# Set-up of an LSTM and GRU kernel: input transfers in another order and on other queues, and the transpositions of x moved behind the recurrent products of steps 1 and 2

## The edit

The first group of x comes on ScalarE's queue into a tile of its own, b_cols on GpSimd's queue, and Wx heads the queue of SyncE. The rest of x comes in one transfer in which each partition takes eight successive time steps of one batch row; a transposing matmul then takes one step offset for all (block, batch) pairs, and the copies into X2 are strided. The GRU biases are issued ahead of x, and the U weights behind GpSimd's scaling of b. Ahead of step 0 only its own 32 columns are multiplied by Wx; the 96 others follow behind the gates of step 0. The transpositions and the C products stand behind the recurrent products of steps 1 and 2, the formation of V and the seeds of the GRU banks move along, and three filler products fall away.

```diff
     BUSY = 4
-    x_groups = x.rearrange("b (q t) d -> q t b d", t=TG)
+    x_group0 = x.rearrange("b (q t) d -> q t b d", t=TG)[0]
+    x_blocks = x.rearrange("b (a s) d -> (b a) (s d)", s=2 * TG)
     out_groups = out.rearrange("b (q t) d -> q t b d", t=TG)
...
         ident = sb("ident", [P, P])
-        x_rows = sb("x_rows", [P, Q, D])
+        x0_rows = sb("x0_rows", [P, D])
+        x_rows = sb("x_rows", [P, 2 * TG * D])
         cond_rows = sb("cond_rows", [N, D])
...
         cond_ps = y_ps
-        xT_ps = [r_ps[0], hz_ps[0], hz_ps[1]]
-        XT_GROUPS = [(0, 1), (1, 4), (4, Q)]
+        xT_ps = [r_ps[0], hz_ps[1], y_ps]
         V_COLS = P
...
             return 0.5 if g < 3 else 1.0
+        X2_ODD = X2[:, :].rearrange("p (a h w) -> p a h w", h=2, w=P)[:, :, 1, :]
+        X2_EVEN = X2[:, :].rearrange("p (a h w) -> p a h w", h=2, w=P)[:, :, 0, :]
+        def xT_groups(i):
+            return xT_ps[i][:, :].rearrange("p (s b a) -> p a s b", s=TG, b=N)
+        def as_groups(X_):
+            return X_.rearrange("p a (s b) -> p a s b", b=N)
+        X2_COPIES = ((X2[:, 0:P], xT_ps[0][:, 0:P]),
+                     (as_groups(X2_ODD[:, 0:1, :])[:, 0], xT_groups(1)[:, 0]),
+                     (as_groups(X2_ODD[:, 1:4, :]), xT_groups(1)[:, 1:4]),
+                     (as_groups(X2_EVEN[:, 1:4, :]), xT_groups(2)[:, 1:4]))
+        X2_TRANSPOSES = (1, 2, 2, 3)
+        X2_FIRST_USE = {0: 1, 2: 2, 4: 4}
         def run_slots(slot):
...
         def _(sp):
-            sp.dma_start(x_rows[:, 0, :], x_groups[0]).then_inc(x0_in, 16)
             sp.dma_start(Wx_raw[:, :], Wx).then_inc(wx_in, 16)
             sp.dma_start(Wh_raw[:, :], Wh).then_inc(wh_in, 16)
-            for j in range(TG):
-                sp.dma_start(x_rows[j * N:(j + 1) * N, 1:Q, :],
-                             x.rearrange("b (q t) d -> t b q d", t=TG)[j, :, 1:Q, :]).then_inc(x_in, 16)
+            for j, w in enumerate((b_r, b_z, b_h)):
+                sp.dma_start(gb[:, j:j + 1], w.rearrange("(d a) -> d a", a=1)).then_inc(gb_in, 16)
+            sp.dma_start(x_rows[:, :], x_blocks).then_inc(x_in, 16)
             for j, w in enumerate((C_r, C_z, C)):
                 sp.dma_start(gC[:, j, :], w).then_inc(gc_in, 16)
-            for j, w in enumerate((b_r, b_z, b_h)):
-                sp.dma_start(gb[:, j:j + 1], w.rearrange("(d a) -> d a", a=1)).then_inc(gb_in, 16)
             for j, w in enumerate((W_r, W_z, W)):
...
         def _(pool):
+            pool.dma_start(b_cols[:, :], b.rearrange("(g d) -> d g", g=NG),
+                           allow_slow_non_contiguous=True).then_inc(b_in, 16)
             nc.gpsimd.memset(ident[:, :], 0.0).then_inc(ident_zero, 1)
...
                                     base=0, pattern=[[-1, P]], channel_multiplier=1).then_inc(ident_ready, 1)
-            for j, w in enumerate((U_r, U_z, U)):
-                pool.dma_start(gU_raw[:, j, :], w).then_inc(gu_in, 16)
             pool.wait_ge(b_in, 16)
...
                                         gate_scale(g), None, ALU.mult).then_inc(b_ready, 1)
+            for j, w in enumerate((U_r, U_z, U)):
+                pool.dma_start(gU_raw[:, j, :], w).then_inc(gu_in, 16)
             def slot(t):
...
                     pool.wait_ge(h_ready, 2 * p + 2)
-                    for i, (first, _) in enumerate(XT_GROUPS):
-                        if p == first * TG // 2:
-                            pool.wait_ge(x2_ready, i + 1)
+                    if p in X2_FIRST_USE:
+                        pool.wait_ge(x2_ready, X2_FIRST_USE[p])
                     if p >= 2:
...
         def _(act):
-            act.dma_start(b_cols[:, :], b.rearrange("(g d) -> d g", g=NG),
-                          allow_slow_non_contiguous=True).then_inc(b_in, 16)
+            act.dma_start(x0_rows[:, :], x_group0).then_inc(x0_in, 16)
             act.dma_start(cond_rows[:, :], cond).then_inc(cond_in, 16)
...
                                ).then_inc(o_seeded, 1)
-            def seed_gru(p):
+            def seed_hz(p):
                 nc.scalar.copy(hz_ps[p % 2][:, 0:4 * N], V_hz[:, :, :, :].rearrange("p t g n -> p (t g n)")
                                ).then_inc(gru_seeded, 1)
+            def seed_r(p):
                 nc.scalar.copy(r_ps[p % 2][:, 0:2 * N], V_r[:, :, :].rearrange("p t n -> p (t n)")
...
             def x2_copy(i):
-                a, e = XT_GROUPS[i]
-                act.wait_ge(xT_ready, i + 1)
-                nc.scalar.mul(X2[:, a * P:e * P], xT_ps[i][:, 0:(e - a) * P], 2.0).then_inc(x2_ready, 1)
+                dst, src = X2_COPIES[i]
+                act.wait_ge(xT_ready, X2_TRANSPOSES[i])
+                nc.scalar.mul(dst, src, 2.0).then_inc(x2_ready, 1)
             def slot(t):
...
                     x2_copy(0)
-                    x2_copy(1)
                     act.wait_ge(b_ready, NG)
...
                 if t == 1:
+                    x2_copy(1)
+                    act.wait_ge(v_ready, 3)
+                    act.wait_ge(opened, 5)
+                    seed_hz(0)
+                    seed_r(0)
+                if t == 2:
+                    act.wait_ge(opened, 6)
+                    seed_r(1)
                     x2_copy(2)
-                    act.wait_ge(v_ready, 3)
-                    act.wait_ge(opened, 6)
-                    seed_gru(0)
-                if t == 2:
+                if t == 3:
                     act.wait_ge(opened, 7)
-                if t % 2 == 0 and 2 <= t < T:
-                    if t >= 4:
-                        act.wait_ge(hh_ready, t - 2)
-                    seed_gru(t // 2)
+                    seed_hz(1)
+                    x2_copy(3)
+                if t % 2 == 0 and 4 <= t < T:
+                    act.wait_ge(hh_ready, t - 2)
+                    seed_hz(t // 2)
+                    seed_r(t // 2)
                 if t % TG == TG - 1 and t // TG + 2 < Q:
...
                     stt(g_cols(g), An[:, gb_, :], -0.5, Pz[:, gb_, :], ALU.mult, ALU.add).then_inc(g_ready, 1)
-                if t == 0:
+                if t == 1:
                     v_setup()
-                if t == 1:
                     dve.wait_ge(gw_in, 48)
...
                     nc.vector.tensor_scalar(gW[:, 2, :], gW_raw[:, 2, :], 0.5, None, ALU.mult).then_inc(gw_ready, 1)
+                if t == 2:
                     dve.wait_ge(gu_in, 48)
...
             def x_transpose(i):
-                a, e = XT_GROUPS[i]
-                pe.wait_ge(x0_in if i == 0 else x_in, 16 if i == 0 else 16 * TG)
-                for q in range(a, e):
-                    last = mm_first(xT_ps[i][:, (q - a) * P:(q - a + 1) * P], x_rows[:, q, :], ident[:, :])
+                for s_ in range(TG):
+                    c = ((2 - i) * TG + s_) * D
+                    last = mm_first(xT_ps[i][:, s_ * P:(s_ + 1) * P], x_rows[:, c:c + D], ident[:, :])
                 last.then_inc(xT_ready, 1)
...
             pe.wait_ge(ident_ready, 1)
-            x_transpose(0)
-            keep_busy(2)
+            pe.wait_ge(x0_in, 16)
+            mm_first(xT_ps[0][:, 0:P], x0_rows[:, :], ident[:, :]).then_inc(xT_ready, 1)
             pe.wait_ge(cond_in, 16)
...
             for g in range(NG):
-                mm(gate_cols(0, g), Wx_raw[:, g * P:(g + 1) * P], x_half[:, :] if g < 3 else x_first[:, :])
+                mm(gate_cols(0, g)[:, 0, :], Wx_raw[:, g * P:(g + 1) * P], (x_half if g < 3 else x_first)[:, 0:N])
             pe.wait_ge(condT_ready, 2)
...
                     mm(gate_cols(0, O)[:, 0, :], Wh_raw[:, O * P:(O + 1) * P], condT_half[:, :]).then_inc(o_pre, 1)
+                    pe.wait_ge(gates_ready, 1)
+                    for gate in (*IFG, O):
+                        if gate == O:
+                            pe.wait_ge(o_ready, 1)
+                        mm(gate_cols(0, gate)[:, 1:TG, :], Wx_raw[:, gate * P:(gate + 1) * P],
+                           (x_half if gate < 3 else x_first)[:, N:TG * N])
                 elif t < T:
...
                     recurrent(t, O).then_inc(o_pre, 1)
-                if t == 0:
+                if t == 1:
+                    pe.wait_ge(x_in, 16)
                     x_transpose(1)
+                    pe.wait_ge(x2_ready, 1)
+                    open_bank(r_ps[0], 2 * N)
+                    open_bank(hz_ps[0], 4 * N)
+                    open_bank(r_ps[1], 2 * N)
                     pe.wait_ge(gc_in, 48)
...
                     last.then_inc(v_ps_ready, 1)
-                    keep_busy(1)
-                if t == 1:
+                if t == 2:
+                    pe.wait_ge(v_ready, 3)
                     x_transpose(2)
-                    pe.wait_ge(x2_ready, 2)
-                    open_bank(r_ps[0], 2 * N)
-                    open_bank(r_ps[1], 2 * N)
-                    open_bank(hz_ps[0], 4 * N)
-                if t == 2:
+                if t == 3:
                     pe.wait_ge(x2_ready, 3)
...
                     y_x1(k - 1)
-                if s_ == 1 and k + 1 < Q:
```

(4 more changed lines are left out.)

## The computation

```python
# LSTM, first h = cond, first c = 0
a = x[:, t] @ Wx + b + h @ Wh
i, f, o = sigmoid(a[:, :128]), sigmoid(a[:, 128:256]), sigmoid(a[:, 256:384])
g = tanh(a[:, 384:])
c = f * c + i * g
h = o * tanh(c)
x1 = x + h_of_every_step
# GRU over x1, first h = 0; vz = cond @ C_z + b_z, vr and vh alike
z = sigmoid(x1[:, t] @ W_z + h @ U_z + vz)
r = sigmoid(x1[:, t] @ W_r + h @ U_r + vr)
hh = tanh(x1[:, t] @ W + (r * h) @ U + vh)
h = (1 - z) * h + z * hh
out = x1 + h_of_every_step
```

## The kernel as it stood

| | us |
|---|---|
| median of 3 runs | 79.45 |
| profiled execution | 79.26 |
| its span in the profile | 77.2 |
| PE busy | 66.2 (86%) |
| DVE busy | 45.8 (59%) |
| ACT busy | 44.9 (58%) |
| POOL busy | 9.8 (13%) |

### Profiler output for the unedited kernel

One profiled execution on the slowest core, in us unless ns is written; L12 is line 12 of the kernel. 1 busy time (PEld: TensorE's weight loads), 2 busy tenths in 40 slices (PEclk: granted clock), 3 DMA queues, 4 the chain that ended last, 5 costly groups with the idle time before them and its releaser, 6 DMA issues.

```text
span 77.2 us, 3689 instructions
## 1 busy us (share of the span) xinstructions
PE 66.2 (86%) x1480; PEld 54.8 (71%) x1480; DVE 45.8 (59%) x251; ACT 44.9 (58%) x245; POOL 9.8 (13%) x29
## 2 busy tenths in 40 slices
PE   5999199987999899899979997899799979797820
PEld 2247198776988798789878987798789877765410
DVE  0362338566667666776676667566766676674420
ACT  0622367577578757875777586758674847472300
POOL 4990001010101010101010101010101001010000
PEclk9999999999999999999999999999999999999999
DMA  0799900000000100010001000100010001000101
GB/s 0 180 293 202 167 26 0 0 8 0 8 8 0 34 8 0 0 42 0 0 8 34 8 0 0 42 8 0 8 34 0 8 0 34 0 8 2 32 0 34
DMA packets 4419, 2.40 MB, mean 31 GB/s; under 512 B 1252, under 2 KB 4100, under 8 KB 4404
## 3 DMA queue, kind: packets, MB, share of 16 engines
q1 hardware_dynamic: 3732, 1.97, 10.9%
q0 software_dynamic: 96, 0.20, 1.0%
q10 hardware_dynamic: 576, 0.02, 0.4%
HBM read 1.66 MB, written 0.52 MB: 28 GB/s over the span
## 4 chain that ended last, share of the span: by engine, by line
PE 68%; DMA 7%; ACT 6%; DVE 6%; SPq 4%; issue 4%
PE lstm_ps L465 21%; PE hz_ps L465 20%; PE r_ps L465 14%; DMA x_rows<-in_x_dram 7%; PE o_ps L465 6%; DVE RH L363 4%; PE y_ps L465 3%; ACT tr L317 3%; PE hz_ps L472 2%; PE y_ps L472 2%; SPq L215 2%; DVE vu L363 1%; ACT gates L309 1%; ACT hh L333 1%; SPq L211 1%
## 5 line engine op out<-in xcount | busy, mean ns | idle before, releaser
L465 PE MATMUL lstm_ps<-H,Wh_s 128*64 128x32 f32 x372 | 16.4, 224 | 0.0
L465 PEld LDWEIGHTS lstm_ps<-H,Wh_s 128*64 128x64 f32 x372 | 13.4, 137 | 0.5 <-DVE H L363 0.2
L465 PE MATMUL hz_ps<-RH,gU 128*64 128x32 f32 x124 | 9.6, 230 | 4.6 <-DVE RH L363 4.1
L465 PEld LDWEIGHTS hz_ps<-RH,gU 128*64 128x64 f32 x124 | 6.5, 134 | 9.2 <-DVE RH L363 7.7
L363 DVE SCALAR_TENSOR_TENSOR Pz<-tz,hh 128x32 f32<-128x32 f32 x32 | 6.2, 192 | 11.1 <-ACT hh L333 11.1
L259 POOL TENSOR_TENSOR X<-X,H 128x64 f32<-128x64 f32 x16 | 5.1, 319 | 58.6 <-DVE H L363 34.5
L333 ACT ACTIVATE hh<-hz_ps 128x32 f32<-128x32 f32 x32 | 6.3, 197 | 10.1 <-PE hz_ps L465 9.4
L309 ACT ACTIVATE gates<-lstm_ps 128x96 f32<-128x96 f32 x32 | 8.0, 250 | 4.9 <-PE lstm_ps L465 4.8
L363 DVE SCALAR_TENSOR_TENSOR vu<-gates 128x64 f32<-128x64 f32 x32 | 7.2, 226 | 4.4 <-ACT gates L309 2.6
L465 PE MATMUL hz_ps<-G,gU 128*64 128x32 f32 x124 | 9.5, 228 | 0.0
L317 ACT ACTIVATE tr<-r_ps 128x32 f32<-128x32 f32 x31 | 6.1, 197 | 5.6 <-PE r_ps L465 5.2
(11 more groups left out here) (87 smaller groups left out, 120.5 us busy)
## 6 DMA issues: line engine op xcount, KB each, us to landing
out_dram<-y_rows SPq DMA_DIRECT2D x8, 64.0 KB
x_rows<-in_x_dram SPq DMA_DIRECT2D x4, 112.0 KB, 4.7
Wx_raw<-in_L_cond_Wx_dram SPq DMA_DIRECT2D x1, 256.0 KB, 3.1
Wh_raw<-in_L_cond_Wh_dram SPq DMA_DIRECT2D x1, 256.0 KB, 4.9
x_rows<-in_x_dram SPq DMA_DIRECT2D x1, 64.0 KB
gU_raw<-in_L_cond_U_r_dram POOLq DMA_DIRECT2D x1, 64.0 KB, 3.8
gU_raw<-in_L_cond_U_z_dram POOLq DMA_DIRECT2D x1, 64.0 KB, 4.4
gU_raw<-in_L_cond_U_dram POOLq DMA_DIRECT2D x1, 64.0 KB, 5.1
```

What stands on the lines that cost most here:

```text
L465: last = nc.tensor.matmul(out_[c:c + STRIP], lhsT[:, c:c + STRIP], rhs, start=False, stop=False, skip_group_check=True)
```

## Forecast, written ahead of the run

The recurrence was taken to bind each step to the one before, so earlier gates of steps 2 and 3 carry to the end. 0.6 + 1.7 - 1.0 - 0.3 = 1.0 us gained, giving 78.4 us, range 77.4 to 79.6.

## Timing with the edit

New time over old: 1.032, so slower.

The changed kernel takes 82.09 us (median of 4 runs, 81.42 to 82.57) against 80.17 us for the kernel before (4 runs, 79.41 to 80.99). The ratio is 1.032, with a 95% interval of 1.022 to 1.043: slower by 3.2%. It is taken over fast executions alone, without the two of the kernel before that took 80.9 and 81.0 us, which is why it is more than that of the two medians. The profiled execution took 81.71 us with a span of 79.8 us, 2.6 us more than before. The mean granted clock of TensorE fell from 1.00 to 0.956.

A forecast was written before the change was run, and what follows sets the result against it.

The forecast's parts named there:

- an earlier start: Before step 0: with Wx and Wh heading their queue and only 32 columns multiplied first, the first gates come 0.6 us sooner.
- the fillers taken out: TensorE's set-up stretch: dropped filler products, together with fewer transfers, were said to return little; no figure in the sum.
- The wait for x between steps 0 and 1: Gates of step 0 to 1: an excess of 1.76 us, transpositions and C products included, moves away; 1.7 us gained.
- What is given back in steps 1 and 2: Moved transpositions, C products, V and seeds delay later gates: 1.0 us lost in step 1, about 0.3 more in step 2.
- The other side: Start: b_cols on GpSimd's queue lands 3 us later, first products start near 7.2, time near 80.2 us; no separate chance.

## Afterwards

### Why the prediction was wrong

The prediction was 78.4 us, in a range of 77.4 to 79.6, with a chance of 0.06 for a slow-down over 2%. Measured were 82.09 us, 3.2% slower. Two terms of its sum failed: the 0.6 us for an earlier start, which came out as 0.03 since other inputs landed later, and the fillers taken out, put at next to nothing, where the low clock that followed cost about 2.5 us.

- **Main cause: the early inputs on their new queues.** The change put the first group of x, with cond behind it, on ScalarE's queue, and b_cols on GpSimd's. On one chip the changed kernel took 81.95 us (80.30 to 82.64), with both transfers back on their old queues and all else of the change kept 78.70 us (78.15 to 79.73; 78.71 in an earlier set of runs): the move of these inputs cost 3.25 us, more than the whole slow-down. Which of queue and issue order made them late was not tried. With only the x group back it took 80.93 us, with only b_cols back 82.03 us, so neither alone does it: in the first of these traces TensorE waited 0.87 us for the seeds from b_cols, in the second 1.61 us for x.
- **The start: wrong.** I took 0.6 us off the first gates because Wx and Wh were issued sooner, and treated the other inputs as being there in time. The first gates came at 7.55 rather than 7.58 us. The seeds from b_cols began at 5.37 us (3.11 before), the first x transposition at 5.30 (4.24 before), that of cond at 6.16 (5.61 before). With both transfers back the first gates came at 7.24 us in one trace, and at 7.79 in another one in which the first x group itself landed 0.5 us later.
- **The clock: left out of the sum, and nearly all of the loss in the traces.** The change also took out three filler products, matmuls without a use that keep TensorE at work; I called that of little worth. TensorE was idle or nearly so from 4.1 to 6.5 us but for two short transpositions, and the granted clock then stood at 0.50 (1.2 GHz) from about 8 to 11.4 us, and once more from 21.6 to 25.0. With three fillers put in and nothing else, the trace has neither. There step 1 takes 1.95 us rather than 2.41, step 2 2.61 rather than 3.39 and step 7 1.90 rather than 3.20: 0.46 + 0.78 + 1.30 = 2.54 us, about the whole difference of 2.59 us between the traces of before and after. With both transfers back and no filler, half rate did not vanish, but it ended by 9.5 us (9.9 in the second trace) and did not come again. The Trainium skill, "TensorE: Matmul & The Clock Gate", section "What's actually happening", says that "the default state is throttled, and activity releases the throttle". The trace with the transfers back agrees: TensorE started at half rate, was busy from 5.5 us on, and was at full rate by 9.5.
- **The wait for x between steps 0 and 1: right.** I took 1.7 us off the stretch of 3.62 us between the gates of steps 0 and 1, as the twelve transpositions that waited for x moved away. At full clock, with the fillers put in, it is 1.95 us, a gain of 1.67.
- **What is given back in steps 1 and 2: right in kind, too small in sum.** Behind the recurrent products of steps 1 and 2 the moved transpositions and C products lengthen those steps; I counted 1.0 us between the gates of steps 1 and 2 and 0.3 us in the next. At full clock they are 2.61 - 1.86 = 0.75 us and 2.34 - 1.95 = 0.39 us. Missed was the step from 3 to 4, which takes 2.40 us rather than 1.86 in every kernel with this new placement. The gain of 1.67 and the cost of 0.75 + 0.39 + 0.54 = 1.68 cancel: from the first gates on, the placement is worth nothing in the traces at full clock. The quickest executions on one chip say a little more, 78.15 us with both transfers back against 79.01 for the kernel before; the two profiled ones with both back took 79.07 and 79.73 us, so no trace shows where that lies. That 78.70 lies near the forecast of 78.4 does not bear the sum out.

The missed 0.54 us is ScalarE's, in the timeline of the changed kernel:

```profile
16.96 0.54 PE L490 MATMUL lstm_ps<-H,Wh_s 128*64 128x32 f32 x12
...
17.11 0.27 ACT L301 COPY hz_ps<-V_hz 128x128 f32<-128x128 f32 x1
...
17.31 0.49 ACT L320 ACTIVATE X<-y_ps 128x384 f32<-128x384 f32 x1
...
17.68 0.49 ACT L291 COPY lstm_ps<-b_ifg 128x384 f32<-128x384 f32 x1
...
18.09 0.26 ACT L327 ACTIVATE gates<-lstm_ps 128x96 f32<-128x96 f32 x1
```

The gate products end at 17.50, but ScalarE first seeds a GRU bank, copies the last part of X2 (0.49 us, new in this slot) and seeds the next LSTM bank, and reads the gates at 18.09.

- **The other side: the right transfer, the wrong price.** The rival that I named was b_cols landing late on GpSimd's queue, which would end at 80.2 us. It came 2.3 us late, not 3. That it would be joined by the x group and the clock I did not see.

Three things stay open. The first is the second low stretch. It came in three of the eight traces with the new placement: the changed kernel once of twice, the one with only b_cols back, and the one with both back and the fillers in. It was in neither of the two traces with the old placement. In the step from 4 to 5 TensorE then waits 0.76 us (0.40 in the kernel before), which makes a link plausible; but the traces without the second stretch have the same wait, and no run tells it apart from chance.

The second is how much of the medians is clock. Of the executions that were not profiled only the mean granted clock and the span are on record. The mean is 0.948 to 0.978 in seven of the eight executions of the changed kernel and 0.993 or more in all eight with both transfers back, which fits the account. But it is 0.975 to 0.978 in six of fourteen executions of the kernel before as well (80.7 to 82.1 us), so the old order is not free of a low clock, and the mean can miss one at the start.

The third is why the start differs. Up to 4.1 us TensorE's products are the same in every trace but the one with three fillers put in. In the changed kernel without fillers, x late finds them at full rate at 5.3 us, and they fall to half at about 8; x early finds them at half rate, which lasts until 12.6 us with b_cols late and until 9.5 to 9.9 with both early. What decides between these was not tested.

### What to carry to other kernels

A transfer that the first products need is best kept where it lands early; here, issuing the larger weights sooner won nothing, since the small inputs then arrived last. Filler products and the idle time around them belong in the sum when set-up work is moved: a wait that is saved can come back as longer products while the clock is low (1.95 us rather than 1.07 for sixteen transpositions). A move that takes a copy off one slot of an in-order engine has to be followed to the slot where it ends up, here 0.54 us in step 4.

### What the runs showed of the hardware

- The same 64 KB transfer of the first x group took 0.74 us to issue on SyncE's queue and 1.18 us on ScalarE's (1.13 with b_cols ahead of it). On ScalarE's queue its transposition began at 5.26 to 5.73 us, on SyncE's at 3.91 to 4.74. Wx was issued beside it or ahead of it in the first case, behind it in the second; which of queue and order made it late wasn't tried.
- b_cols, 512 scattered words, took 0.92 us to issue on GpSimd's queue against 0.42 to 0.47 on ScalarE's. The Trainium skill, "DMA: Bandwidth & Descriptors", section "Issuing engine by pattern", holds the sync and scalar path to be generally faster than GpSimd's; the issue times agree. From the start of the issue to the first seed it took 3.4 to 4.3 us on GpSimd's queue and 2.3 to 3.4 on ScalarE's. The 3.4 stands on both sides (x group alone back, b_cols alone back), so the queue by itself does not set the landing.
- The clock column can miss a low clock at the start. With both transfers back it reads 1.00 in this view (the same columns as above):

```profile
6.00:8.00 2.00, 1.87 (x33) 1.74 (x32) 0.42 (x2) 0.41 (x2) 1.01 (x2) 1.00 0.75 278
8.00:10.00 2.00, 2.00 (x40) 2.00 (x38) 0.31 (x2) 1.11 (x5) 0.00 (x0) 1.00 0.93 271
```

Yet there four products of 96 columns took 0.53 us, as long as in the changed kernel at a recorded 0.50 (0.54), against 0.34 at full rate. So the length of a product of known shape is the surer sign. One execution of the changed kernel took 82.57 us with a mean clock of 0.997; a low clock at its start that the column did not show would explain it, but no trace of it exists.
- The same kernel lands its inputs up to 0.5 us apart from one execution to the next (the first x transposition at 4.19 and at 4.74 us), and the kernel before ranged from 79.0 to 82.1 us, more than the effects of its parts.
